# Five column bands of 64 places with rows moved between them, and one first-column chunk for two tiles, in a two-layer graph network kernel

## The chip, the cores and the metric

One core of a Trainium2 chip. The metric is the device time of one execution in microseconds, lower is better. The whole program is one launch on one core.

## The reference

```python
x = _layernorm(x + relu(adj @ (item_feat @ W_item.T + b_item) + x @ W_user.T + b_user))
d_inv_sqrt = jnp.sum(adj, axis=1) ** (-0.5)
A_norm = d_inv_sqrt[:, None] * adj * d_inv_sqrt[None, :]
x = _layernorm(x + relu(A_norm @ x @ W))
```

`adj` is 10000 x 10000 float32, 400 MB, with a value at about 0.0002 of its places and on the whole diagonal; `x` and `item_feat` are 10000 x 128. The kernel has to find the values of `adj`, and then both layers are sums of a few rows each.

## The kernel before, in words

The 10000 rows are 79 tiles of 128 (the last has 16). `adj` streams through a ring of seven pieces of 128 x 2500, four to a tile, issued by SP (`load`, L494 and L495). For each piece ACT takes the sign (`sign`, L946), and PE folds the signs: five matmuls of 500 columns with powers of two (`fold`, L710), so that after four pieces one bank holds for each row and each of 500 columns a number whose bits say in which of 20 blocks a value stands. DVE reads up to 16 such numbers per row and turns them into up to 16 codes (`find`, L1139 to L1168), codes being column numbers, largest first.

**Bands and lists.** The columns are cut into five bands (`ENDS`, in tiles: 28, 40, 53, 65, 79). Every tile of rows has a list of its entries in each band. Bands 0 to 3 have 64 places, the first columns' band (`WIDE`) 128, so that three chunks of 128 places (`CH`) hold a tile: two bands each in chunk 0 and 1, the wide band in chunk 2. `offsets` (L714, five small matmuls on PE) counts from the per-row totals `cs_all` where each row's entries start in each list. `row_steps` (L1122, DVE) makes step matrices of them, `entry_fields` (L726, PE) spreads the rows' fields over the places, and `entries` (L1170, DVE) reads off column and row of each place.

**Layer 1.** POOL gathers for each chunk the values from `adj` (`vraw`, L642) and the items' rows (`G`, L646), DVE builds scatter tables (`M`, L1207), PE multiplies (`aggregate`, L738), DVE adds the diagonal, and the projection, residual and norm follow. `y`, the scaled x1, is stored by ACT (L955).

**Layer 2** needs y of other tiles. A chunk here is a band of two neighbouring tiles (64 places each), or the wide band of one tile. A chunk whose columns are all stored may be gathered early, in the stream: a planner at the top of the function writes for each iteration at most five chunks (`early`, `EARLY`), whose gathers POOL issues (`gather_y`, L612), whose tables DVE builds (`scatter2`, L1258), whose products PE makes (`sum_chunks`, L797) and whose sums DVE adds (`add_sums`, L1266 and L1270). What is left comes after the stream in `rounds` (late chunks, L1373 and on), with the last norm and the stores.

**The order around the change** is written by hand, engine by engine, in a loop over iterations i, each of which works on several tiles:

```python
DVE:  own_diagonal(i-1), row_steps(i-2), norm(i-6), add_sums(i-2), scatter2 of early[i-1],
      find(i-1), entries(i-2), scatter(i-3), add_diagonal(i-4), residual(i-5)
PE:   fold(i,0), entry_fields(i-2), transpose_agg(i-5), fold(i,1), transposes, project(i-5),
      fold(i,2), aggregate(i-4), W1(i-6), fold(i,3), sum_chunks(i-1), offsets(i-1)
ACT:  sign(i,0), scale_y(i-7), own_rows(i-2), sign(i,1), copies, sign(i,2), copies, sign(i,3), sqrt(i-5)
POOL: early gathers of i, then values and rows of tile i-2
```

Engines run their own lists in order and meet at semaphores. ACT's last operation of an iteration is the square root of tile i-5 (L1015), which waits for the variance, DVE's last operation of its iteration i (`residual`, L1226). Afterwards nine iterations drain the pipeline, and then come the rounds. At the end a flag says whether any list was too long; if so, a dense path computes everything again.

## Time and profile before

| | |
|---|---|
| runs | 1313.78, 1314.94, 1315.1 us, median 1314.94 |
| the profiled execution | 1312.53 us, its span 1310.9 us |
| DVE busy | 1035.4 us, 79% of the span |
| PE, ACT, POOL busy | 904.3 (69%), 891.5 (68%), 742.8 us (57%) |
| mean granted TensorE clock | 0.79 |
| DMA | 443.03 MB, 338 GB/s over the span |

The first 1100 us or so are the stream of `adj` with 14 us for a tile, the rest drains the pipeline and works off the late chunks. Shares of busy time are means over these two stages, which have little in common.

### The profile page before, as it was taken

How to read it: one execution, taken by the hardware profiler on the slowest of the kernel's cores; microseconds unless marked ns; L12 is line 12 of the kernel's file. 1: busy time of each engine (PE TensorE's matmuls, PEld its weight loads, DVE VectorE, ACT ScalarE, POOL GpSimd, SP SyncE). 2: the span in 40 equal slices, each digit the busy share in tenths (PEclk: the TensorE clock that was granted, in tenths of full speed). 3: DMA queues.
4: the chain of work that ended last, by engine and by line, in shares of the span. 5: the costliest groups of instructions: out<-in, count | busy, mean ns of one | idle time of the engine just before them, and what ended most of it. 6: DMA issues, size and time to landing. Idle time of an engine off the chain costs nothing. (4 is left out here: it accounts for less than half of the span.)

```text
span 1310.9 us, 20968 instructions
## 1 busy us (share of the span) xinstructions
PE 904.3 (69%) x4587; PEld 528.9 (40%) x4587; DVE 1035.4 (79%) x5383; ACT 891.5 (68%) x1288; POOL 742.8 (57%) x912
## 2 busy tenths in 40 slices
PE   3667766677766666767667767767876787858653
PEld 1234444333333333444434434434444444435442
DVE  3587787887877777888888888988899798764796
ACT  5777787877877777667887678777777777411144
POOL 1335435445354445775566757576675677566774
PEclk9688788877778898787988889887889888565555
DMA  9999999999999999999999999999999997101143
GB/s 381 405 409 408 366 400 405 391 403 409 408 386 402 395 392 391 357 367 398 403 403 388 401 379 388 397 402 405 376 397 395 394 369 225 27 20 34 41 112 88
DMA packets 111476, 443.03 MB, mean 338 GB/s; under 512 B 23664, under 2 KB 64164, under 8 KB 71348
## 3 DMA queue, kind: packets, MB, share of 16 engines
q1 hardware_dynamic: 66004, 410.46, 78.5%
q0 software_dynamic: 22816, 20.92, 5.6%
q10 hardware_dynamic: 22528, 10.25, 2.8%
q8 instruction: 43, 0.70, 0.2%
q14 instruction: 85, 0.70, 0.1%
HBM read 441.75 MB, written 10.24 MB: 345 GB/s over the span
## 5 line engine op out<-in xcount | busy, mean ns | idle before, releaser
L946 ACT ACTIVATE signs<-arena 128x2500 bf16<-128x2500 f32 (+1 forms) x316 | 721.2, 2283 | 67.9 <-DMA arena<-in_adj_dram 55.8
L710 PE MATMUL bank<-signs,pow 128*128 128x500 bf16 (+1 forms) x1580 | 490.1, 451 | 318.5 <-ACT signs L946 316.3
L710 PEld LDWEIGHTS bank<-signs,pow 128*128 128x128 bf16 (+1 forms) x1580 | 155.4, 111 | 530.7 <-ACT signs L946 373.2
L646 POOL DMA_INDIRECT G<-in_L_gnn_item_feat_dram,jall x237 | 237.5, 1002 | 72.2 <-issue 71.9
L642 POOL DMA_INDIRECT vraw<-in_adj_dram,vix x237 | 228.0, 962 | 68.7 <-issue 64.5
L636 POOL TENSOR_TENSOR vix<-rel,tile_base 128x3 uint32<-128x3 uint32 x79 | 15.3, 194 | 290.7 <-DVE vall L1202 252.8
L612 POOL DMA_INDIRECT Gy<-y_scratch,jpair x145 | 146.2, 1008 | 47.3 <-issue 41.4
L1015 ACT ACTIVATE sq<-agg 128x2 f32<-128x2 f32 x79 | 16.0, 202 | 193.0 <-DVE agg L1226 192.7
L612 POOL DMA_INDIRECT Gy<-y_scratch,jall x78 | 78.1, 1002 | 61.1 <-PE bank L797 31.8
L797 PE MATMUL bank<-Gy,My 64*128 64x128 f32 (+1 forms) x576 | 82.8, 333 | 17.4 <-DMA Gy<-y_scratch,jpair 11.5
L738 PEld LDWEIGHTS bank<-G,M 128*128 128x128 f32 x474 | 83.4, 238 | 17.5 <-issue 7.9
L797 PEld LDWEIGHTS bank<-Gy,My 64*128 64x128 f32 (+1 forms) x576 | 64.0, 218 | 43.1 <-issue 31.1
L1217 DVE SCALAR_TENSOR_TENSOR agg<-own,diag,bank 128x129 f32<-128x129 f32 x79 | 27.5, 348 | 68.0 <-PE bank L738 67.9
L738 PE MATMUL bank<-G,M 128*128 128x129 f32 x474 | 80.8, 316 | 0.0
L1207 DVE TENSOR_SCALAR M<-iota_e,rall,vall 128x128 f32<-128x128 f32 x237 | 69.5, 354 | 3.7 <-DVE vall L1202 0.6
L1126 DVE CAST fields<-bank 128x21 bf16<-128x21 f32 x79 | 13.9, 176 | 66.0 <-PE bank L723 64.4
L1139 DVE TENSOR_REDUCE low_all<-bank 128x1 f32<-128x500 f32 x79 | 52.8, 669 | 13.3 <-PE bank L710 13.3
L946 ACT ACTIVATION_READ_ACCUMULATOR signs<-arena 128x1 f32 (+1 forms) x316 | 59.0, 187 | 0.0
L966 ACT ACTIVATE arena<-arena,sq 128x128 f32<-128x128 f32 x79 | 31.7, 402 | 38.5 <-ACT arena L960 38.5
L1024 ACT ACTIVATE arena<-arena 128x128 f32<-128x128 f32 x79 | 32.5, 482 | 34.8 <-DVE arena L1393 34.8
L765 PE MATMUL bank<-WuT,xT 128*128 128x128 f32 x158 | 50.2, 410 | 0.0
L764 PE MATMUL bank<-bias,rs 2*128 2x128 f32 x158 | 46.9, 384 | 0.0
(179 smaller groups left out, 1824.1 us busy)
## 6 DMA issues: line engine op xcount, KB each, us to landing
arena<-in_adj_dram SPq DMA_DIRECT2D x312, 1250.0 KB, 16.3
own<-in_L_gnn_item_feat_dram ACTq DMA_DIRECT2D x78, 64.0 KB
y_scratch<-arena ACTq DMA_DIRECT2D x78, 64.0 KB, 8.1
arena<-in_x_dram SPq DMA_DIRECT2D x9, 512.0 KB, 16.2
out_dram<-arena SPq DMA_DIRECT2D x18, 256.0 KB, 2.4
vraw<-in_adj_dram,vix POOLq DMA_INDIRECT x237
G<-in_L_gnn_item_feat_dram,jall POOLq DMA_INDIRECT x237
Gy<-y_scratch,jpair POOLq DMA_INDIRECT x145, 4.7
```

Source lines behind the costliest of these rows:

```text
L612: pool.indirect_dma_start(into, None, y_dram[0:known, :], bass.IndirectOffsetOnAxis(ap=index, axis=0), bounds_check=known - 1, oob_is_err= ...
L642: pool.indirect_dma_start(vraw[r][:, q:q + 1], None, adj_flat, bass.IndirectOffsetOnAxis(ap=vix[r][:, q:q + 1], axis=0)).then_inc(s_vg[r], 16)
L646: pool.indirect_dma_start(G[r][:, q, 0:D], None, item, bass.IndirectOffsetOnAxis(ap=jall[:, t * CH + q:t * CH + q + 1], axis=0), bounds_ch ...
L710: last = nc.tensor.matmul(psM[t % 2][:, 0:CW], pow2[0:n, blk, :], src[0:n, j * CW:(j + 1) * CW], start=(blk == 0), stop=(blk == NB - 1))
L738: last = nc.tensor.matmul(psG, M[t % 2][:, q, :], G[r][:, q, :], start=(q == 0), stop=(q == CH - 1))
L764: nc.tensor.matmul(psZ, rs2[:, :], bias2[:, 0:D], start=True, stop=False)
L765: nc.tensor.matmul(psZ, xT[t % 2][:, :], WuT[:, :], start=False, stop=False)
L797: return nc.tensor.matmul(into, tables[h, :], gathered[h, :], start=first, stop=last)
L946: nc.scalar.activation(signs[k % SIGN_RING][0:n, :], piece[k % ADJ_RING][0:n, :], ACT.Sign, accum_out=sgn_all[0:n, t, p:p + 1]).then_inc(s ...
L1024: nc.scalar.activation(zacc[:, t, :], xall[:, t, :], ACT.Identity, bias=nmr2[:, t:t + 1], scale=rstd2[:, t:t + 1]).then_inc(s_o, 1)
L1139: nc.vector.tensor_reduce(low_all[:, t:t + 1], m, AX_X, ALU.min)
L1207: last = nc.vector.tensor_scalar(M[t % 2][:, q, :], iota_e[:, :], rall[:, c:c + 1], vall[:, c:c + 1], ALU.is_equal, ALU.mult)
```

## The change

The bands become 18, 32, 49, 63 and 79 tiles, all with 64 places. A tile's entries in the first band then fill half a chunk, and two neighbouring tiles, an even and the odd one behind it, share that chunk in layer 1 and in layer 2. A row whose entries would go over place 64 of a band's list hands all its entries in that band to the next band of higher columns. For this PE makes running counts per band (`ranks`) and DVE corrects `cs_all` (`move_rows`), ahead of `offsets`. The planner's rules on which chunks may be taken together are simpler: per iteration only even or only odd bands, two tiles to each chunk.

The layer-1 gathers become five for two tiles and kind where there were six (values: 4 + 1 shared; rows: 4 + 1 shared). Layer 2 has 200 chunks for 239; 154 of them are planned early (before: 183), 126 in iterations up to 78 (148) and 28 from 79 on (35), and 46 are left for the rounds (56). The sums added early are 274 (209).

```diff
-    ENDS = (28, 40, 53, 65, NT)
+    ENDS = (18, 32, 49, 63, NT)
     NBD = len(ENDS)
-    WIDE = NBD - 1
+    FIRST = NBD - 1
...
+        options = []
+        for e in range(2):
+            ready = [u for u in units if u not in order and u[0] > 0 and u[0] % 2 == e
+                     and LAST_TILE[u[0]] <= i - 8 and known_at(u) <= i - 8]
+            mates = collections.Counter(u[1] for u in ready)
+            ready.sort(key=lambda u: (-mates[u[1]], u[1], -u[0]))
+            now = []
+            for u in ready:
+                tiles_now = sorted({t for v in now + [u] for t in tiles_of(v)})
+                if len(now) < EARLY and len(tiles_now) <= 2 * LSLOTS:
+                    now.append(u)
+            options.append(sorted(now, key=lambda u: (u[1], u[0])))
+        now = max(options, key=len)
...
+                n, k = (3 if closes(t) else 2), t // 2
...
+                if n == 3:
+                    pool.wait_ge(s_valp, max(k - 1, 0))
+                    pool.indirect_dma_start(vraw_p[k % 2][:, :], None, adj_flat,
+                                            bass.IndirectOffsetOnAxis(ap=vix[r][:, 2:3], axis=0)
+                                            ).then_inc(s_vgp[k % 2], 16)
...
+            def ranks(t):
+
+                pe.wait_ge(s_codes, t + 1)
+                pe.wait_ge(s_idx, t)
+                nc.tensor.matmul(psUpto, upto[:, :], cs_all[:, t, 2:NS], start=True, stop=False)
+                nc.tensor.matmul(psUpto, nupto[:, :], cs_all[:, t, 1:NBD], start=False, stop=True).then_inc(s_rank, 1)
+
             def offsets(t):
 
-                pe.wait_ge(s_codes, t + 1)
+
+                pe.wait_ge(s_move, t + 1)
                 pe.wait_ge(s_idx, t)
                 starts, ends = cs_all[:, t, 0:NBD], cs_all[:, t, 1:NS]
                 nc.tensor.matmul(psS[:, 0:NBD], before[:, :], ends, start=True, stop=False)
                 nc.tensor.matmul(psS[:, 0:NBD], nbefore[:, :], starts, start=False, stop=True)
+                nc.tensor.matmul(psTot, ones_m[:, :], ends, start=True, stop=False)
+                nc.tensor.matmul(psTot, nones_m[:, :], starts, start=False, stop=True)
...
-                for q in range(CH):
-                    last = nc.tensor.matmul(psG, M[t % 2][:, q, :], G[r][:, q, :],
-                                            start=(q == 0), stop=(q == CH - 1))
-                last.then_inc(s_agg, 1)
+                for q in range(2):
+                    nc.tensor.matmul(psG, M[t % 2][:, q, :], G[r][:, q, :], start=(q == 0), stop=False)
+                pe.wait_ge(s_Mp, k + 1)
+                pe.wait_ge(s_Gp[k % 2], 16 * (k // 2 + 1))
+                nc.tensor.matmul(psG, Mp[k % 2][h, :], Gp[k % 2][h, :], start=False, stop=True).then_inc(s_agg, 1)
...
                     fold(i, 0)
                 if live(i - 2):
-                    entry_fields(i - 2)
+                    offsets(i - 2)
                 if live(i - 5):
                     transpose_agg(i - 5)
...
                     fold(i, 2)
+                if live(i - 2):
+                    entry_fields(i - 2)
                 if live(i - 4):
                     aggregate(i - 4)
...
                     sum_chunks(i - 1)
                 if live(i - 1):
-                    offsets(i - 1)
+                    ranks(i - 1)
...
+            def move_rows(t):
+
+
+                dve.wait_ge(s_rank, t + 1)
+                link(nc.vector.tensor_tensor(in_band[:, :], cs_all[:, t, 2:NS], cs_all[:, t, 1:NBD], ALU.subtract))
+                link(nc.vector.scalar_tensor_tensor(out=moved[:, :], in0=psUpto, scalar=float(HALFP), in1=in_band[:, :],
+                                                    op0=ALU.is_gt, op1=ALU.mult))
+                nc.vector.tensor_tensor(cs_all[:, t, 1:NBD], cs_all[:, t, 1:NBD], moved[:, :], ALU.add).then_inc(s_move, 1)
...
                 for b in range(2):
-                    nc.vector.tensor_tensor(steps_m[:, 0:2, half(b, t)],
-                                            iota_e[:, 0:HALFP].unsqueeze(1).to_broadcast([P, 2, HALFP]),
-                                            psS[:, b:WIDE:2].unsqueeze(2).to_broadcast([P, 2, HALFP]), ALU.is_ge)
-                nc.vector.tensor_tensor(steps_m[:, 2, :], iota_e[:, :], psS[:, WIDE:NBD].to_broadcast([P, P]),
-                                        ALU.is_ge).then_inc(s_steps, 1)
+                    last = nc.vector.tensor_tensor(steps_m[:, 0:3 - b, half(b, t)],
+                                                   iota_e[:, 0:HALFP].unsqueeze(1).to_broadcast([P, 3 - b, HALFP]),
+                                                   psS[:, b:NBD:2].unsqueeze(2).to_broadcast([P, 3 - b, HALFP]), ALU.is_ge)
+                last.then_inc(s_steps, 1)
...
-                    nc.vector.tensor_tensor(slot[h, 0:2], entry_no[h, 0:2], psF[h, 1 + b:NF + 4 + b:NF + 2], ALU.subtract)
-                link(nc.vector.tensor_tensor(slot[:, 2:3], entry_no[:, 2:3], psF4[:, 2, 1 + WIDE:2 + WIDE], ALU.subtract))
+                    n = 3 - b
+                    nc.vector.tensor_tensor(valid[r][h, 0:n], entry_no[h, 0:n], psTot[h, b:NBD:2], ALU.is_lt)
+                    link(nc.vector.tensor_tensor(slot[h, 0:n], entry_no[h, 0:n],
+                                                 psF[h, 1 + b:2 + b + (n - 1) * (NF + 2):NF + 2], ALU.subtract))
...
+                if t % 2:
+
+                    h, of = half(FIRST, t - 1), (t - 1) * CH + 2
+                    nc.vector.tensor_copy(jall[h, t * CH + 2:t * CH + 3], jall[h, of:of + 1])
+                    nc.vector.tensor_copy(rall[h, t * CH + 2:t * CH + 3], rall[h, of:of + 1])
+                    nc.vector.tensor_copy(valid[r][h, 2:3], valid[(t - 1) % RING][h, 2:3])
+                    nc.vector.tensor_copy(rel[r][h, 2:3], rel[(t - 1) % RING][h, 2:3]).then_inc(s_idx, 1)
+                else:
+                    h = half(FIRST, t)
+                    nc.vector.tensor_scalar(rel[r][h, 2:3], rel[r][h, 2:3], float(P * N), None,
+                                            ALU.add).then_inc(s_idx, 1)
...
+            def scatter_shared(t):
+
+                r, k, c = t % RING, t // 2, t * CH + 2
+                dve.wait_ge(s_vgp[k % 2], 16 * (k // 2 + 1))
+                dve.wait_ge(s_idx, t + 1)
+                nc.vector.tensor_tensor(vall[:, c:c + 1], vraw_p[k % 2][:, :], valid[r][:, 2:3], ALU.mult).then_inc(s_valp, 1)
+                dve.wait_ge(s_valp, k + 1)
+                dve.wait_ge(s_agg, max(2 * k - 2, 0))
+                nc.vector.tensor_scalar(Mp[k % 2][:, :], iota_e[:, :], rall[:, c:c + 1], vall[:, c:c + 1],
+                                        ALU.is_equal, ALU.mult).then_inc(s_Mp, 1)
...
                 if live(i - 1):
                     own_diagonal(i - 1)
                 if live(i - 2):
-                    row_steps(i - 2)
+                    move_rows(i - 2)
                 if live(i - 6):
                     norm(i - 6)
                 if i >= 2 and early[i - 2]:
                     add_sums(i - 2)
+                if live(i - 2):
+                    row_steps(i - 2)
+                if live(i - 3) and closes(i - 3):
+                    scatter_shared(i - 3)
                 for c in early[i - 1] if i >= 1 else []:
                     dve.wait_ge(s_L2, max(c - (MRING - 1), 0))
                     scatter2(c, M2[c % MRING][:, :], s_M2)
```

How it moves instructions, first on PE, between the fourth folds of one iteration and the first of the next, around the 30th tile. Before (L710 are folds, L797 products of early chunks, L719 to L723 the offsets, L729 the entry fields):

```order
L710 MATMUL bank<-signs,pow 128x500 x5
L797 MATMUL bank<-Gy,My 128x128 x5
L719 MATMUL bank<-cs_all,before 128x5
L720 MATMUL bank<-cs_all,nbefore 128x5
L721 MATMUL bank<-cs_all,shift 128x5
L722 MATMUL bank<-cs_all,nident 128x5
L723 MATMUL bank<-codes_1,delta 128x16
L710 MATMUL bank<-signs,pow 128x500 x5
L729 MATMUL bank<-fields,steps_m 128x38 x3
```

The same place in the changed kernel, where L737 are folds, L835 products, L745 and L746 the ranks and L754 to L760 the offsets:

```order
L737 MATMUL bank<-signs,pow 128x500 x5
L835 MATMUL bank<-Gy,My 128x128 x8
L745 MATMUL bank<-cs_all,upto 128x4
L746 MATMUL bank<-cs_all,nupto 128x4
L737 MATMUL bank<-signs,pow 128x500 x5
L754 MATMUL bank<-cs_all,before 128x5
L755 MATMUL bank<-cs_all,nbefore 128x5
L756 MATMUL bank<-cs_all,ones_m 128x5
L757 MATMUL bank<-cs_all,nones_m 128x5
L758 MATMUL bank<-cs_all,shift 128x5
L759 MATMUL bank<-cs_all,nident 128x5
L760 MATMUL bank<-codes_0,delta 128x16
```

The offsets stood ahead of the next iteration's first folds and now stand behind them; two matmuls are new in them. The entry fields, still on PE, come later in the same iteration:

```order
L795 MATMUL bank<-ident,agg 128x128
L796 MATMUL bank<-ident,agg 1x128
L737 MATMUL bank<-signs,pow 128x500 x5
L787 MATMUL bank<-ident,arena 128x128
L812 MATMUL bank<-ident,arena 128x128
L802 MATMUL bank<-bias,rs 128x128
L803 MATMUL bank<-WuT,xT 128x128
L804 MATMUL bank<-WiT,aggT 128x128
L737 MATMUL bank<-signs,pow 128x500 x5
L766 MATMUL bank<-fields,steps_m 128x38 x3
```

L766 stood behind the first folds and is now behind the third. On DVE, from the end of an iteration (the diagonal, L1114) to find (L1139), before:

```order
L1114 SCALAR_TENSOR_TENSOR junk_d,diag<-arena,ident 128x128 [waits signs_written1]
L1126 CAST fields<-bank 128x21 [waits entry_fields_ready,offsets_ready]
L1127 TENSOR_TENSOR fields<-bank,fields 128x16 [waits vector_steps]
L1129 TENSOR_TENSOR steps_m<-iota_e,bank 128x2x64 x2
L1132 TENSOR_TENSOR steps_m<-iota_e,bank 128x128
L1231 RECIPROCAL scales<-sq 128x2 [waits std_ready]
L1232 TENSOR_SCALAR arena<-res,agg,scales 128x128 [waits vector_steps]
L1139 TENSOR_REDUCE low_all<-bank 128x1 [waits signs_folded3]
```

and in the changed kernel (L1159 to L1162 are `move_rows`, L1302 and L1303 the norm, L1168 to L1171 the row steps, L1276 and L1279 the shared scatter):

```order
L1159 TENSOR_TENSOR in_band<-cs_all 128x4 [waits ranks_in_bands_ready]
L1160 SCALAR_TENSOR_TENSOR moved<-bank,in_band 128x4 [waits vector_steps]
L1162 TENSOR_TENSOR cs_all<-cs_all,moved 128x4 [waits vector_steps]
L1302 RECIPROCAL scales<-sq 128x2 [waits std_ready]
L1303 TENSOR_SCALAR arena<-res,agg,scales 128x128 [waits vector_steps]
L1168 CAST fields<-bank 128x21 [waits entry_fields_ready,offsets_ready]
L1169 TENSOR_TENSOR fields<-bank,fields 128x16 [waits vector_steps]
L1171 TENSOR_TENSOR steps_m<-iota_e,bank 128x3x64
L1171 TENSOR_TENSOR steps_m<-iota_e,bank 128x2x64
L1276 TENSOR_TENSOR vall<-vraw_p,valid 128x1 [waits indices_ready,shared_values_gathered0]
L1279 TENSOR_SCALAR Mp<-iota_e,rall,vall 128x128 [waits aggregate_ready,shared_values_masked]
L1180 TENSOR_REDUCE low_all<-bank 128x1 [waits signs_folded3]
```

The row steps stood first and now come behind the moved rows and the norm (and behind `add_sums`, where an iteration has sums). ACT's list is the same as before.

## Rows read from the trace of the kernel before

**Rows 1.** Windows from tile 4's find: engines' busy us, PEclk, DMA share, GB/s

```profile
77.25:1143.36 1066.11, 768.43 (x4007) 442.03 (x4007) 877.21 (x4621) 797.10 (x1110) 613.72 (x742) 0.83 0.97 378
1143.36:1310.90 167.54, 98.53 (x440) 72.05 (x439) 120.56 (x531) 43.35 (x133) 107.10 (x108) 0.52 0.22 58
```

**Rows 2.** Waits of the whole program: total us, times, longest

```profile
ACT sq L1015 <- DVE agg L1226: 192.7, 71, 9.7
...
DVE fields L1126 <- PE bank L723: 64.4, 42, 5.8
```

**Rows 3.** Find's first operation: its line's summary, and tile 4 in DVE's timeline

```profile
L1139 DVE TENSOR_REDUCE low_all<-bank x79: 658/669/677, 26.0 to 1143.4; 128x1 f32<-128x500 f32 x79
...
77.25 0.67 DVE L1139 TENSOR_REDUCE low_all<-bank 128x1 f32<-128x500 f32 x1
```

**Rows 4.** Timeline (start, us, engine, line): DVE's last operation, ACT's sign, PE's folds

```profile
186.44 0.15 DVE L1226 TENSOR_SCALAR agg<-agg 128x1 f32<-128x1 f32 x1
...
186.74 2.27 ACT L946 ACTIVATE signs<-arena 128x2500 bf16<-128x2500 f32 x1
...
189.16 1.23 PE L710 MATMUL bank<-signs,pow 128*128 128x500 bf16 x5 [2.29 <-ACT signs L946]
...
190.22 0.23 PE L729 MATMUL bank<-fields,steps_m 128*128 128x38 bf16 x3
...
195.77 2.28 ACT L946 ACTIVATE signs<-arena 128x2500 bf16<-128x2500 f32 x1
...
271.16 2.27 PE L710 MATMUL bank<-signs,pow 128*128 128x500 bf16 x5 [3.76 <-ACT signs L946]
...
284.48 2.27 PE L710 MATMUL bank<-signs,pow 128*128 128x500 bf16 x5 [1.62 <-ACT signs L946]
286.54 0.30 PE L729 MATMUL bank<-fields,steps_m 128*128 128x38 bf16 x3
```

**Rows 5.** Timeline at 296 us: PE's offsets, DVE's row steps, norm and find

```profile
296.23 0.17 PE L719 MATMUL bank<-cs_all,before 128*128 128x5 bf16 x1
...
296.33 0.37 PE L723 MATMUL bank<-codes,delta 128*128 128x16 f32 x2
...
296.74 0.18 DVE L1126 CAST fields<-bank 128x21 bf16<-128x21 f32 x1 [1.77 <-PE bank L723]
...
297.63 0.15 DVE L1231 RECIPROCAL scales<-sq 128x2 f32<-128x2 f32 x1
...
298.09 0.67 DVE L1139 TENSOR_REDUCE low_all<-bank 128x1 f32<-128x500 f32 x1
```

**Rows 6.** DVE's timeline: early tables, find, end of its iteration, early sums

```profile
1108.50 1.10 DVE L1258 TENSOR_SCALAR My<-iota_e,rpair,vpair 128x128 f32<-128x128 f32 x4
1109.53 0.66 DVE L1139 TENSOR_REDUCE low_all<-bank 128x1 f32<-128x500 f32 x1
...
1119.24 0.15 DVE L1226 TENSOR_SCALAR agg<-agg 128x1 f32<-128x1 f32 x1
...
1120.90 1.66 DVE L1270 TENSOR_TENSOR arena<-arena,bank 128x128 f32<-128x128 f32 x8
```

**Rows 7.** DVE's timeline: the first operation of a merge and the one behind it

```profile
1104.03 0.16 DVE L1247 COPY jpair<-jall 64x2 uint32<-64x2 uint32 x1
...
1105.33 0.28 DVE L1114 SCALAR_TENSOR_TENSOR junk_d<-arena,ident 128x128 bf16<-128x128 f32 x1
```

**Rows 8.** POOL's first and last late gather of 56, and the gathers' DMA queue

```profile
1220.09 1.00 POOL L612 DMA_INDIRECT Gy<-y_scratch,jpair  x1 [0.30 <-issue]
...
1294.11 0.99 POOL L612 DMA_INDIRECT Gy<-y_scratch,jpair  x1 [0.30 <-issue]
...
q0 software_dynamic: 22816, 20.92, 5.6%
```

**Rows 9.** DVE's timeline in the rounds: two groups of eight tiles, one behind the other

```profile
1239.90 1.28 DVE L1373 TENSOR_TENSOR arena<-arena,bank 128x512 f32<-128x512 f32 x2
...
1245.81 1.27 DVE L1373 TENSOR_TENSOR arena<-arena,bank 128x512 f32<-128x512 f32 x2
```

More of the change, by code:

```diff
@@ L118, in in_turn, with known_at @@
-    def in_turn(t, chunks):
-        return sorted((c for c in chunks if t in tiles_of(order[c])), key=lambda c: place(order[c][0], t))
-    units = [(WIDE, t) for t in range(NT)] + [(b, k) for b in range(WIDE) for k in range(NP)]
+        return [t for t in (2 * unit[1], 2 * unit[1] + 1) if t < NT]
+    def known_at(unit):
+        b, last = unit[0], tiles_of(unit)[-1]
+        return last if b == FIRST else merges[merge_of[last]][1] - 1
+    units = [(b, k) for b in range(NBD) for k in range(NP)]
@@ L133, in gnn_kernel @@
+        now = max(options, key=len)
         tiles_now = sorted({t for u in now for t in tiles_of(u)})
-        now = number(tiles_now, now)
         early.append([len(order) + n for n in range(len(now))])
         order += now
-        early_sums.append([(t, in_turn(t, early[i])) for t in tiles_now])
+        early_sums.append([(t, [c for c in early[i] if t in tiles_of(order[c])]) for t in tiles_now])
     early += [[], []]
@@ L597, in gather_y @@
                 known = min((LAST_TILE[b] + 1) * P, N)
[L598 to L599 removed]
+                if b == FIRST:
+                    last = tiles_of(order[c])[-1]
+                    index = jall[:, last * CH + 2:last * CH + 3]
                 else:
```

150 lines of the change are left out of this document (76 added, 74 removed).

## The prediction

> **What bounds the kernel now.** I read the windows of the whole program first, then the waits, then the timeline of one iteration at a time, and last POOL's and DVE's timelines behind the stream. From the find of tile 4 at 77.25 us to that of tile 78 at 1143.36 us [rows 1, 3] the DMA share is 0.97 at 378 GB/s, while DVE is busy for 877.21 of 1066.11 us. That is the stream: 74 iterations, 14.41 us each, 1066.1 us in all. The remaining 167.5 us to the span's end are the tail, with a DMA share of 0.22.
>
> The stream reads as bound by the transfers, but the waits say that it has little room. ACT waits 71 times for DVE's last operation on a tile (`agg`, L1226), 192.7 us in all [rows 2]: its square root (L1015) stands between the fourth sign of one tile and the first of the next. So in 71 of 79 iterations ACT's next tile begins when DVE ends its iteration. That is harmless now, since what the first sign releases (the first five folds on PE, then L729) is not what DVE wants at the start of its next iteration. DVE wants the offsets, issued on PE ahead of those folds, and the DMA ring of seven pieces covers the rest. DVE waits only 64.4 us in 42 waits for them.
>
> **The order on PE is what the change breaks.** The offsets of tile i-2 now need the moved rows, which need the ranks. The ranks take the place of the offsets at the end of an iteration, and the offsets go behind the first five folds of the next one. DVE's `row_steps` waits for them. The round is now closed: DVE's last operation, ACT's square root and first sign, PE's five folds, PE's offsets, DVE's row steps, find, entries, and DVE's last operation again. Its length per tile, from rows, with T as the end of L1226. Small DVE operations are estimates from two rows: 12 copies of a merge take 1.30 us [rows 7], some 0.1 us each, and four row-step operations 0.89 us [rows 5], some 0.2 us each, which I also take for one that the next waits for.
> - T to the start of the folds: L1226 ends at 186.59, the sign starts at 186.74 for 2.27 us, with the square root before it, and the fold starts at 189.16 [rows 4]. That is 2.57 us.
> - Five folds. PE's next matmul starts 1.06 us after their start at full clock (189.16 to 190.22) and 2.06 us at half clock (284.48 to 286.54) [rows 4]. The rows differ in what PE did before: after 2.29 us idle they took 1.23 us, after 3.76 us idle 2.27 us [rows 4]. ACT's fourth sign ends at 198.05, which is T + 11.5 us [rows 4], PE's fourth folds and the ranks at about T + 13, and DVE ends its round at T + 15 or 16; with 2.57 us more to wait PE is then idle for some 5 us where it has no sums. I take half clock for the 47 iterations with at most two early chunks, and full clock for the 27 where six to ten early products fill that gap.
> - Offsets: from the start of the first small matmul at 296.23 to DVE's row steps at 296.74 is 0.51 us for five, which start 0.025 us apart (296.23 to 296.33) [rows 5]. Seven stand there now: 0.57 us.
> - Row steps: 296.74 to 297.63 is 0.89 us [rows 5]. The wide third comparison goes (0.20 us of it) and the others grow to three and two blocks (+0.08): 0.77 us.
> - The shared scatter: one small product and one table for two tiles. A table is 0.26 us within a series, 1.10 us for four [rows 6], the small one 0.2 us with its link: 0.25 us per tile.
> - Find to the end of L1226: 1109.53 to 1119.39 is 9.86 us [rows 6]. One of three tables of M goes (-0.26). `entries` saves a link (-0.08) and pays four one-column copies and a link in every second tile (+0.23): 9.75 us.
>
> The sum is 2.57 + 1.06 + 0.57 + 0.77 + 0.25 + 9.75 = 14.97 us at full clock and 15.97 us at half. What used to stand at the start of DVE's iteration, the diagonal, norm (0.46 us, 297.63 to 298.09 [rows 5]) and up to eight sums (1.66 us [rows 6]), lies beside the wait, and so do the three new operations of `move_rows` (about 0.5 us): together 1.3 to 2.9 us against 4.2. They cost nothing. If the wait for the offsets were gone, move_rows would cost its 0.5 us.
>
> Outside the sum stand the tables of early chunks, built between the row steps and the find: the planner's lists give 126 within the stream (148 before) and 0.26 us each, 33 us. A merge takes 1.30 us (1104.03 to 1105.33), eight of them 10 us.
>
> **The stream**: 47 x 15.97 + 27 x 14.97 + 33 + 10 = 1198 us, against 1066: plus 132 us. With every fold at full clock it is 1151 (plus 85), with every one at half 1225 (plus 159). A further wait is possible: the entry fields now come behind the third folds, and at half clock PE reaches them about when DVE has finished find. Its bounds are 0 and 1 us a tile, the latter from five folds at half clock instead of full. I take 0, being nearer to the rows in which folds two and three follow each other without a wait, and keep up to 40 us for the range.
>
> The Trainium skill (TensorE: Matmul & The Clock Gate, "Loop structure matters more than you think") holds that a PE which waits between its batches runs the next at half clock, and its "Back-to-back issue gap" gives N/1.2 GHz against N/2.4 GHz plus 2.5 ns, so 2.08 against 1.06 us for five of 500 columns. The trace agrees (2.06 and 1.06 us). By that page alone the change, which lengthens PE's wait ahead of the first folds, would be charged with half clock in every iteration, plus 159 us in place of plus 132.
>
> **Transfers.** The software queue's gathers take 5.6% of the span for 713 gathers [rows 8], 0.10 us each. In the stream 79 + 22 fewer are issued, 10 us of DMA time. The round is longer than what DMA needs, so this is worth nothing. It would be worth 10 us if the round did not bind.
>
> **The tail.** POOL issues without a pause: 56 late gathers from 1220.09 to 1294.11 us, 1.32 us apart [rows 8]. The lists give 28 early ones in the last iterations for 35, and 46 late ones for 56: 17 fewer, 22 us. DVE needs 5.91 us per group of eight tiles (1239.90 to 1245.81 [rows 9]), ten groups 59 us, where POOL then needs 46 x 1.32 = 61. The two come level, and DVE also counts its faults first, after the last sums, which move up only with the early gathers. So not all of the 22 arrives: minus 20 us, between minus 12 and minus 25.
>
> **The sum** against the profiled execution: 1310.9 + 132 - 20 = 1423 us of span. Its own time lies 1.6 us above its span, and the median of the runs 2.4 us above that: 1427 us. A measurement of this kernel tells some 0.2% from no change, 2.6 us.
>
> **Rivals.**
> 1. *The round does not bind, DMA does.* The DMA share of 0.97 speaks for it, 71 waits of ACT for DVE against it. The order shows no way for PE to reach the offsets before the first sign. It would be faster: 10 us of transfers and 20 us of tail, 1285 us. This ends on the other side, and it decides if DVE's row steps come no later than now. The Trainium skill (Perfetto Trace Analysis, "Identifying Performance Opportunities") says to improve the most-contended engine, which by the shares is DMA, and to expect the gain there; by it this rival would be the forecast.
> 2. *DVE's own work binds, not the wait.* DVE gains about 0.5 us a tile: 10 us if only the 20 fullest iterations feel it, 40 us if all do, and the tail gives 20 back: 1305 to 1335 us. For it speaks that the offsets' wait may be shorter than I have it, if ACT and PE run ahead; against it the square root, which ACT cannot pass.
> 3. *The change doesn't do what it says*: a list of over 64 entries raises the flag and sends the program down its dense path, which reads the 400 MB of adj twice more. At the stream's 378 GB/s [rows 1] that is over 2100 us more. Counting the reference's adj by the bands and the move rule gives at most 64 in any list (and 170 moves of a row), so it stays away.
>
> **How the numbers follow.** The closed round has 0.88, rival 1 0.06, rival 2 0.05, rival 3 below 0.01. Within the round the time goes from 1310.9 + 85 - 25 + 4 = 1375 us to 1310.9 + 159 + 40 - 12 + 4 = 1502 us. The ends of both are unlikely together; the range of 8 in 10 is 1362 to 1482 us. Faster by over 0.2%: rival 1 and the low end of rival 2, 0.07. Same: 0.01. Slower: 0.92.
>
> **What would show it.** In the profile after, DVE's first operation of row steps should stand behind "PE small matmul" waits in nearly every iteration, 1 to 4 us each and 150 to 250 us in all (64.4 now). The interval between two finds should be 15 to 17 us, the DMA share in the stream 0.85 to 0.9, ACT's wait for data near nothing. The tail from the find of tile 78 should be 143 to 156 us, with 46 late gathers. If the finds are 14 us apart and the share stays at 1.0, the forecast is wrong at its first step.

## The result, and the profile after

The changed kernel takes **1510.45 us** (median of 4 runs, 1508.88 to 1520.79) against 1315.02 us (median of 4, 1313.78 to 1317.0) for the kernel before on the same chip: ratio 1.150, 95% interval 1.145 to 1.155. It is slower, as forecast, but by 195 us in place of 112, and lies outside the range of 1362 to 1482 us.

The windows of the changed kernel, cut at the find of tile 4 and of tile 78 as in [rows 1] (the columns are the same):

```profile
core 0: us, PE busy (x) PEld busy (x) DVE busy (x) ACT busy (x) POOL busy (x), PEclk, DMA share, GB/s
83.18:1368.03 1284.85, 869.44 (x4334) 465.24 (x4334) 898.55 (x4941) 797.30 (x1108) 517.09 (x645) 0.76 0.81 313
1368.03:1509.40 141.37, 82.25 (x405) 60.95 (x405) 115.85 (x534) 43.20 (x132) 89.99 (x92) 0.52 0.25 68
```

The stream grew from 1066.1 to 1284.9 us, the tail shrank from 167.5 to 141.4, and the find of tile 4 comes 5.9 us later than before. The DMA share in the stream fell from 0.97 to 0.81: the transfers no longer bind. DVE is busy for 898.6 of 1284.9 us, so its work alone does not bind either. The waits of the whole program (total us, times, longest):

```profile
POOL vix L651 <- DVE vall L1262: 583.6, 73, 11.6
ACT sq L1047 <- DVE agg L1297: 452.7, 79, 10.2
...
DVE fields L1168 <- PE bank L760: 254.7, 76, 4.7
...
DVE vall L1276 <- DMA vraw_p<-in_adj_dram,vix: 66.0, 38, 5.4
```

ACT's square root waits 452.7 us for DVE (192.7 in [rows 2]) and DVE's row steps 254.7 us for PE's offsets (64.4). The fourth row has no counterpart before: the shared scatter (L1276) waits in every second iteration for the gather of the shared values. Two rounds in the timeline (start, us, engine, line, idle before in brackets), the first with the shared scatter, the second without:

```profile
536.98 0.18 POOL L651 TENSOR_TENSOR vix<-rel,tile_base 128x3 uint32<-128x3 uint32 x1 [9.15 <-DVE vall L1262]
...
538.57 0.15 DVE L1297 TENSOR_SCALAR agg<-agg 128x1 f32<-128x1 f32 x1
...
538.87 2.27 ACT L978 ACTIVATE signs<-arena 128x2500 bf16<-128x2500 f32 x1
...
540.28 0.94 POOL L663 DMA_INDIRECT vraw_p<-in_adj_dram,vix  x1 [0.30 <-issue]
541.29 2.27 PE L737 MATMUL bank<-signs,pow 128*128 128x500 bf16 x5 [4.12 <-ACT signs L978]
...
543.35 0.21 PE L754 MATMUL bank<-cs_all,before 128*128 128x5 bf16 x1
...
544.18 0.18 DVE L1168 CAST fields<-bank 128x21 bf16<-128x21 f32 x1 [4.17 <-PE bank L760]
...
546.88 0.16 DVE L1276 TENSOR_TENSOR vall<-vraw_p,valid 128x1 f32<-128x1 f32 x1 [1.85 <-DMA vraw_p<-in_adj_dram,vix]
...
547.59 0.67 DVE L1180 TENSOR_REDUCE low_all<-bank 128x1 f32<-128x500 f32 x1
...
556.79 0.15 DVE L1297 TENSOR_SCALAR agg<-agg 128x1 f32<-128x1 f32 x1
...
559.50 2.27 PE L737 MATMUL bank<-signs,pow 128*128 128x500 bf16 x5 [4.13 <-ACT signs L978]
...
562.39 0.18 DVE L1168 CAST fields<-bank 128x21 bf16<-128x21 f32 x1 [3.81 <-PE bank L760]
...
563.16 0.67 DVE L1180 TENSOR_REDUCE low_all<-bank 128x1 f32<-128x500 f32 x1
...
567.54 2.29 PE L737 MATMUL bank<-signs,pow 128*128 128x500 bf16 x5
...
569.63 0.30 PE L766 MATMUL bank<-fields,steps_m 128*128 128x38 bf16 x3
...
569.97 0.16 DVE L1218 TENSOR_TENSOR valid<-entry_no,bank 64x3 f32<-64x3 f32 x1 [1.18 <-PE bank L766]
...
574.09 0.15 DVE L1297 TENSOR_SCALAR agg<-agg 128x1 f32<-128x1 f32 x1
```

The predicted round can be followed row by row: DVE's last operation ends at 538.72, the folds start at 541.29, the offsets at 543.35, the row steps at 544.18. Then come two waits that the sum did not hold. The shared values, the third gather in POOL's list, are there only at 546.88, which holds up the find (1.85 us). POOL began this list at 536.98, when DVE's scatter right behind the entries let it. In the next round the third folds end late and the entry fields behind them hold up the entries (1.18 us). The two rounds take 18.2 and 17.3 us.

### The profile page after: what moved, and what is told of

Its sections match the earlier page's. It is cut to its first block and busy times, and to the rows that moved or that the text cites. A ratio compares the mean times of both kernels' runs of the same rounds, so it can differ in the third digit from the quotient of the medians.

```text
span 1509.4 us, 22031 instructions
## 1 busy us (share of the span) xinstructions
PE 998.4 (66%) x4903; PEld 544.1 (36%) x4903; DVE 1053.2 (70%) x5707; ACT 894.0 (59%) x1288; POOL 627.2 (42%) x809
## 5 line engine op out<-in xcount | busy, mean ns | idle before, releaser
L737 PE MATMUL bank<-signs,pow 128*128 128x500 bf16 (+1 forms) x1580 | 545.3, 492 | 321.5 <-ACT signs L978 319.6
L737 PEld LDWEIGHTS bank<-signs,pow 128*128 128x128 bf16 (+1 forms) x1580 | 166.7, 117 | 559.0 <-ACT signs L978 373.7
L1047 ACT ACTIVATE sq<-agg 128x2 f32<-128x2 f32 x79 | 16.1, 203 | 452.7 <-DVE agg L1297 452.7
L651 POOL TENSOR_TENSOR vix<-rel,tile_base 128x2 uint32<-128x2 uint32 (+1 forms) x79 | 15.0, 190 | 633.3 <-DVE vall L1262 583.6
L1168 DVE CAST fields<-bank 128x21 bf16<-128x21 f32 x79 | 14.2, 179 | 254.7 <-PE bank L760 254.7
L667 POOL DMA_INDIRECT G<-in_L_gnn_item_feat_dram,jall x158 | 158.4, 1003 | 48.5 <-issue 47.3
L658 POOL DMA_INDIRECT vraw<-in_adj_dram,vix x158 | 152.5, 965 | 52.7 <-issue 52.2
L745 PE MATMUL bank<-cs_all,upto 128*128 128x4 bf16 x79 | 13.2, 167 | 93.9 <-DVE rel L1241 59.8
L835 PE MATMUL bank<-Gy,My 64*128 64x128 f32 x616 | 61.9, 328 | 7.7 <-DMA Gy<-y_scratch,jpair 2.4
L775 PE MATMUL bank<-G,M 128*128 128x129 f32 x316 | 63.4, 330 | 0.0
L835 PEld LDWEIGHTS bank<-Gy,My 64*128 64x128 f32 x616 | 50.5, 220 | 29.1 <-issue 25.3
L778 PE MATMUL bank<-Gp,Mp 64*128 64x129 f32 x158 | 40.5, 338 | 23.0 <-DMA Gp<-in_L_gnn_item_feat_dram,jall 22.8
L1276 DVE TENSOR_TENSOR vall<-vraw_p,valid 128x1 f32<-128x1 f32 x40 | 6.5, 161 | 66.0 <-DMA vraw_p<-in_adj_dram,vix 66.0
L1267 DVE TENSOR_SCALAR M<-iota_e,rall,vall 128x128 f32<-128x128 f32 x158 | 47.8, 345 | 3.0 <-DVE vall L1262 0.2
L745 PEld LDWEIGHTS bank<-cs_all,upto 128*128 128x128 bf16 x79 | 7.7, 97 | 116.4 <-issue 115.3
L775 PEld LDWEIGHTS bank<-G,M 128*128 128x128 f32 x316 | 49.0, 222 | 0.0
```

Of the source, the lines that this page charges most:

```text
L658: pool.indirect_dma_start(vraw[r][:, q:q + 1], None, adj_flat, bass.IndirectOffsetOnAxis(ap=vix[r][:, q:q + 1], axis=0)).then_inc(s_vg[r], 16)
L667: pool.indirect_dma_start(G[r][:, q, 0:D], None, item, bass.IndirectOffsetOnAxis(ap=jall[:, t * CH + q:t * CH + q + 1], axis=0), bounds_ch ...
L737: last = nc.tensor.matmul(psM[t % 2][:, 0:CW], pow2[0:n, blk, :], src[0:n, j * CW:(j + 1) * CW], start=(blk == 0), stop=(blk == NB - 1))
L775: nc.tensor.matmul(psG, M[t % 2][:, q, :], G[r][:, q, :], start=(q == 0), stop=False)
L778: nc.tensor.matmul(psG, Mp[k % 2][h, :], Gp[k % 2][h, :], start=False, stop=True).then_inc(s_agg, 1)
L835: return nc.tensor.matmul(into, tables[h, :], gathered[h, :], start=first, stop=last)
```

## The experiments

Unless said, a kernel has one time, so differences of less than some 6 us are not read: the kernel before spread over 1312.4 to 1320.5 us in 7 runs, and c2 gave 1297.4 us in one run and a median of 1303.3 in six others. "Stream" is the time from the start of tile 4's find to that of tile 78's, "tail" the rest of the span, both read in DVE's timeline of one profiled run. The short labels are explained one by one below the table.

| kernel | time | stream | tail |
|---|---|---|---|
| before | 1315.0 | 1066.1 | 167.5 |
| b2 (fields moved) | 1473.4 | 1230.3 | 164.3 |
| b3 (offsets moved) | 1471.4 | 1222.0 | 167.3 |
| b1 (both moved) | 1507.4 | 1258.2 | 167.3 |
| the changed kernel | 1510.5 | 1284.9 | 141.4 |
| a1 (offsets ahead of the folds) | 1496.4 | 1271.2 | 141.4 |
| d1 (changed kernel, matmuls ahead of the folds) | 1494.0 | 1266.4 | 141.1 |
| a2 (shared scatter late) | 1470.5 | 1247.1 | 141.0 |
| a3 (shared values gathered first) | 1469.7 | 1246.0 | 141.0 |
| f2 (gather left) | 1502.0 | 1275.1 | 142.4 |
| f1 (third fold left) | 1467.9 | 1243.7 | 140.9 |
| e1 (neither left) | 1441.0 | 1214.8 | 142.4 |
| g1 (e1, matmuls ahead of the folds) | 1403.7 | 1178.0 | 140.9 |
| c1 (round opened, gather left) | 1392.7 | 1169.4 | 142.6 |
| a6 (round short) | 1317.4 | 1095.9 | 142.4 |
| c2 (round opened, gather early) | 1303.3 | 1078.1 | 142.6 |
| h1 (c2, shared scatter behind the find) | 1300.7 | 1079.6 | 142.2 |

**The order alone, in the kernel before: b1, b2, b3.** b1 gives the kernel before the change's order and nothing else:

```diff
                 if live(i):
                     fold(i, 0)
                 if live(i - 2):
-                    entry_fields(i - 2)
+                    offsets(i - 2)
...
                     fold(i, 2)
+                if live(i - 2):
+                    entry_fields(i - 2)
...
-                if live(i - 1):
-                    offsets(i - 1)
```

and on DVE `row_steps(i - 2)` goes behind the norm and the sums.

> The kernel before with the order alone: offsets behind the next iteration's first folds, entry fields behind the third, row steps behind norm and sums; bands, chunks and gathers stay. If the closed round (DVE's last operation, ACT's square root and sign, five folds, offsets, row steps) is the cause, a tile takes 2.57 + 2.06 + 0.51 + 0.89 + 9.86 = 15.9 us at half clock, and the time is about 1470 us (1400 at full clock). If DVE's added work or the shared chunk is the cause, the time stays at 1315 us. Anything between says what share of the loss of 195 us the order has.

Measured: 1507.4 us. In the kernel before, the order alone costs 192 us, nearly the 195 of the whole change, and the rival that the new work does all of it is out. That the new work has a loss of its own, which the shorter tail and an overlap conceal, came out below. The 37 us over the expected 1470 are not in the first closed round alone: DVE's entries wait 43.8 us for the entry fields here. b2 moves only the entry fields, b3 only the offsets and row steps (with the entry fields behind the second fold).

> The kernel before (1315) with only the entry fields of tile i-2 moved from behind the first fold of iteration i to behind its third; the offsets stay at the end of iteration i-1, so the row steps and the find wait for no fold of the same round. Theory (the offsets' place alone closes the round): the find starts at once, the entries are reached 6 us after the round's start and wait some 3 us for the third fold, the round stays near the 14.4 us that it has: 1315 to 1345. Rival (the two moves share the loss alike): 1400 or more, with DVE's wait at the entries for the fields' matmul above 150 us in all.

> The kernel before (1315) with the offsets of tile i-2 behind the first fold of iteration i, the row steps behind norm and sums, and the entry fields behind the second fold, ahead of the transposes: the other half of the change's order, without the third fold. Theory (two closed rounds, each too long by itself): this is the round through the first fold alone, 15.0 us at full clock and 16.0 at half: 1400 to 1445. Rival (only the entry fields' place costs, as the order with the fields behind the third fold alone took 1473): 1315 to 1340.

The theories of both runs fell. b2 took 1473.4 us: the entry fields' place, which was to cost at most 30 us, costs 158 alone, and DVE's entries wait 289.0 us for them, as the rival had it (over 150). b3 took 1471.4, over both its theory (up to 1445) and its rival. The two moves cost 158 and 156 us alone and 192 together. In b2's timeline:

```profile
541.83 0.15 DVE L1226 TENSOR_SCALAR agg<-agg 128x1 f32<-128x1 f32 x1
...
544.54 1.23 PE L710 MATMUL bank<-signs,pow 128*128 128x500 bf16 x5 [3.83 <-ACT signs L946]
...
548.27 2.27 PE L710 MATMUL bank<-signs,pow 128*128 128x500 bf16 x5 [1.87 <-ACT signs L946]
...
552.63 2.29 PE L710 MATMUL bank<-signs,pow 128*128 128x500 bf16 x5
...
554.71 0.30 PE L729 MATMUL bank<-fields,steps_m 128*128 128x38 bf16 x3
...
555.05 0.32 DVE L1176 TENSOR_TENSOR slot<-entry_no,bank 64x2 f32<-64x2 f32 x2 [5.90 <-PE bank L729]
...
559.06 0.15 DVE L1226 TENSOR_SCALAR agg<-agg 128x1 f32<-128x1 f32 x1
```

This is a second closed round. DVE's last operation lets ACT begin a tile; the third sign, the third folds and the entry fields come 12.7 us after it (541.98 to 554.71), and the entries and all that DVE has behind them 4.5 us later: 17.23 us a tile. In b3's timeline, the first round:

```profile
541.31 0.15 DVE L1226 TENSOR_SCALAR agg<-agg 128x1 f32<-128x1 f32 x1
...
544.07 2.25 PE L710 MATMUL bank<-signs,pow 128*128 128x500 bf16 x5 [5.95 <-issue]
...
546.11 0.21 PE L719 MATMUL bank<-cs_all,before 128*128 128x5 bf16 x1
...
546.89 0.18 DVE L1126 CAST fields<-bank 128x21 bf16<-128x21 f32 x1 [4.61 <-PE bank L723]
...
547.79 0.67 DVE L1139 TENSOR_REDUCE low_all<-bank 128x1 f32<-128x500 f32 x1
...
557.44 0.15 DVE L1226 TENSOR_SCALAR agg<-agg 128x1 f32<-128x1 f32 x1
```

It is 16.13 us long, and of the 78 intervals between finds 36 are 16.0 to 16.2 us: close to the predicted round at half clock (15.97, or 15.9 with the old kernel's work, as b1's expectation has it). The total is over what b3 was expected to take: 59 of 73 first folds in the stream ran at half clock and only 10 at full, and rounds with a merge or early tables took some 17.4.

**One part put back in the changed kernel: a1, a2, a3.** a1 puts `offsets(i - 2)` ahead of `fold(i, 0)`. a2 builds the shared scatter behind the entries, just ahead of `scatter(i - 3)`, and a3 moves the gather of `vraw_p` ahead of the two of `vraw` in POOL's list.

> The changed kernel with the offsets ahead of the first folds, nothing else moved. The closed round is cut, so the wait of DVE's row steps for PE (255 us) should fall below 100 us. If it alone is the cause the time comes to about 1300 us. If the shared value gather is a second bound, every second iteration keeps its 18 us, since that gather lands about 8 us after DVE's last operation wherever the row steps stand, only the others come down from 15.6 to 13 or 14 us, and the time is about 1380 us with the wait for that gather grown from 66 to over 150 us.

> The changed kernel with DVE's shared scatter behind the entries, beside the tile's own scatter, instead of ahead of the find. The wait of 66 us for the gather goes as in the run before it, but PE's aggregate of the even tile now waits for a table that DVE writes just ahead of add_diagonal: up to 1 us in every second iteration comes back there. 1460 us expected; 1450 if that wait is hidden, 1490 or more if PE's later folds feel it.

> The changed kernel with POOL's gather of the shared values issued ahead of the tile's two others, some 2.5 us sooner. If DVE's wait for it (66 us in 38 waits, 1.7 us each) lies on the path, it goes and the time falls by about 60 us to 1450 us, every second iteration from 18.5 to 16.8 us. If it is hidden behind the round, the time stays at 1510 us.

a1 took 1496.4 us, 14 less, and missed both expected figures (1300 and 1380). Its finds are mostly 11.4 to 15 and 18 to 24 us apart in turn: the rounds without the shared scatter became shorter, but the others longer. Its DVE waits, to be held against those of the changed kernel above:

```profile
DVE vall L1276 <- DMA vraw_p<-in_adj_dram,vix: 194.6, 40, 7.4
DVE valid L1218 <- PE bank L766: 110.8, 36, 5.3
...
DVE fields L1168 <- PE bank L760: 7.1, 18, 0.9
```

The predicted wait is gone (254.7 to 7.1), and the two others take its place: 66.0 to 194.6 us for the shared values, 8.3 to 110.8 us for the entry fields. Three waits stood one behind the other in the same list, and the first hid most of the other two. a2 and a3 remove only the wait for the shared values (0.4 and 3.0 us are left), each in its own way, and each gives 40 us (1470.5 and 1469.7), 10 and 20 less than expected: DVE's wait for the entry fields grew from 8.3 to 34.5 and 60.9 us.

**The two left-out causes, one at a time: e1, f1, f2.** e1 takes both away and leaves the closed round that the prediction worked out: a2's and a3's edits, and

```diff
                     fold(i, 1)
+                if live(i - 2):
+                    entry_fields(i - 2)
...
                     fold(i, 2)
-                if live(i - 2):
-                    entry_fields(i - 2)
```

f1 is e1 with the entry fields behind the third fold again, f2 is e1 without a2's and a3's edits.

> The changed kernel with the offsets left behind the first fold, but the entry fields behind the second one, ahead of the transposes, the shared values gathered first and their scatter behind the entries: the two causes that the prediction left out are taken away, and the closed round that it worked out stays. Theory: the predicted round of 15.0 to 16.0 us, 1395 to 1440 in all. Rival (the loss hangs on the third fold alone): 1340 or less.

> As e1_fields_behind_second_fold (1441), but the entry fields back behind the third fold, where the change has them; the shared values' gather stays harmless. Against 1441 this prices the third fold alone. Theory (the two causes overlap: both hold the same DVE queue in the same round): about 1470, as either gather edit alone left (1470, 1471), so 29 us for the third fold and 40 for the gather on top. Rival (they add up, each some 35): 1476 or more.

> The changed kernel with only the entry fields moved behind the second fold; the shared values are gathered third and their scatter stands ahead of the find, as in the change. Against 1441 this prices the gather alone: its wait is 1.7 us in every second round in the changed kernel, 66 us, of which the rest of the round can give some back. Theory: 1480 to 1505. Rival (the third fold is the greater cause and the gather hides once it is gone): 1441 to 1460.

e1 took 1441.0 us, the upper end of its theory, f1 1467.9, f2 1502.0, the changed kernel 1510.5. The third fold alone costs 27 us, the gather alone 61, both 69.5: they overlap by some 18 us. The first theory of f1 and of f2 holds. f2's shared scatter waits as in the changed kernel:

```profile
DVE vall L1276 <- DMA vraw_p<-in_adj_dram,vix: 71.1, 39, 3.9
```

and its finds are in turn mostly 15.6 and 17.4 to 19.3 us apart, the iterations without and with the shared scatter. In e1 that wait is gone. What remains is the wait of the row steps, and one for the ranks. On PE the third product of the aggregate stands ahead of the ranks and now waits for the late scatter (third row):

```profile
DVE fields L1168 <- PE bank L760: 189.8, 63, 4.8
DVE in_band L1159 <- PE bank L746: 66.6, 35, 3.5
...
PE bank L778 <- DVE Mp L1279: 118.5, 37, 4.8
```

**The clock: d1, g1.** d1 is the changed kernel, g1 is e1, each with

```diff
+            def keep_busy(t):
+                pe.wait_ge(s_mread, max(t - 1, 0))
+                for _ in range(14):
+                    nc.tensor.matmul(psM[t % 2][:, 0:256], ones_m[:, :], pow2[:, 0:2, :], start=True, stop=True)
...
                 if live(i):
+                    if i > 2:
+                        keep_busy(i)
                     fold(i, 0)
```

> The changed kernel with 14 matmuls of 256 columns on constants ahead of every first fold from iteration 3 on, into the bank that the fold then overwrites; the engine stands idle there for 4 us now. Theory (the first fold's five matmuls, at half clock in nearly every round, are in the closed round): the first fold takes 1.3 instead of 2.27 us, the round is 1.0 us shorter 74 times, 1436. If every second round is set by the shared values' gather instead, half of that: 1473. Rival (the clock is no part of the loss, or the matmuls hold the fold up themselves): 1510 or more.

> As e1_fields_behind_second_fold (1441, rounds of 14.8 to 16.3) with 14 matmuls on constants ahead of each first fold, so that its five run at full clock: in the changed kernel that gave 16 us only, where other waits stood in the round. Theory (here the first fold is in the one closed round left): the round falls to 14.8 to 15.1, 50 to 70 us less, 1371 to 1391. Rival (the clock does not set the round): 1430 or more.

d1 took 1494.0 us: 16 less, under both theories' 37 and 74. The rounds without the shared scatter mostly took 14.3 to 15.6 us, but the others still some 18 to 20: the wait for the shared values grew from 66.0 to 83.2 us. g1 took 1403.7, 37 less than e1, between theory and rival. Its timeline:

```profile
540.60 1.69 PE L744 MATMUL bank<-pow,ones_m 128*128 128x256 bf16 x14
...
542.59 1.23 PE L737 MATMUL bank<-signs,pow 128*128 128x500 bf16 x5 [0.30 <-ACT signs L985]
...
544.22 0.18 DVE L1175 CAST fields<-bank 128x21 bf16<-128x21 f32 x1 [1.42 <-PE bank L765]
```

The matmuls on constants fit into the wait, the first folds take 1.23 in place of 2.27 us, and the mean granted clock rises from 0.755 to 0.820. So the half clock is in the round. For the expected 50 to 70 us nearly every first fold of e1 would have had to run at half clock, but only 46 of 73 in the stream did (g1: 3). From the start of the folds to that of the offsets e1's 73 rounds take 124.5 us in all and g1's 86.8, from the offsets to the row steps 65.8 and 45.1. These 58 us did not all arrive: from DVE's last operation to the folds g1 takes 209.0 us in place of 193.3, and from find to DVE's last operation 5 us more. A third of g1's intervals between finds are 14.8 to 15.2 us, about the predicted 14.97.

**Repairs: c1, c2, a6, h1.** c1 opens the round again and keeps all the work of the change: on PE the ranks go ahead of the early sums, the offsets again to the end of the iteration and the entry fields behind the first folds; on DVE the rows are moved at the end of the iteration:

```diff
                 if live(i):
                     fold(i, 3)
+                if live(i - 1):
+                    ranks(i - 1)
                 if i >= 1:
                     sum_chunks(i - 1)
                 if live(i - 1):
-                    ranks(i - 1)
+                    offsets(i - 1)
...
                     merge(merge_of[i - 3])
+                if live(i - 1):
+                    move_rows(i - 1)
```

c2 is c1 with a2's and a3's edits. a6 leaves the round closed but short: offsets ahead of the first fold, entry fields right behind it, a2's and a3's edits. h1 is c2 with the shared scatter between find and entries.

> The changed kernel with the order opened again, everything else of the change kept: the ranks ahead of the early sums, the rows moved as DVE's last step of the iteration, the offsets as PE's last step, the entry fields back behind the first fold. Theory of two causes: the wait for the fields' matmul goes (224 to 243 us in the changed kernel and its variants), but the shared values' gather, third in its queue, lands 8 us after the round's start and the shared scatter now stands for it some 5 us in every second round: 1400 to 1480. Rival (the closed order is the only cause): 1285 to 1320.

> As c1_rows_moved_at_end, and the shared values are gathered ahead of the two others and their scatter built behind the entries. Both theories: 1275 to 1320, the finds 13.9 to 14.6 us apart, the tail near 145 us; the transfers bind the stream (DMA share 0.88 or more). Above 1340 a third cause is missing.

> The changed kernel with the offsets ahead of the first fold and the entry fields right behind it, the shared values gathered ahead of the others and their scatter built behind the entries; rows are still moved at the start of DVE's iteration. The round is still closed but holds only the move, the offsets, the row steps and the work from find to residual, 12.4 to 13.3 us, under the 14 us that the transfers need. Theory: 1290 to 1320, as c2_at_end_shared_early (1297). Rival (a closed round of any length is lost, since the ranks and offsets wait at the head of PE's queue): 1380 or more.

> The kernel of c2_at_end_shared_early again, timed: one look gave 1297.4 against 1316.0. Stream as the kernel before (its transfers bind both), tail 26 us shorter by the 17 gathers and merges of the change: ratio 0.985 to 0.989, faster by over 0.2%. If the single look was luck, 0.998 to 1.002.

> As c2_timed (1303, ratio 0.990), with the shared scatter between the find and the entries in place of behind the entries: DVE's diagonal step waits 83 us in all for the third product of the aggregate there, which waits for this scatter. Theory (part of that is on the path): 1288 to 1300. Rival (transfers bind the stream, so nothing comes of it): within 0.3% of 1303.

c1 took 1392.7 us, a little under its theory, with finds in turn mostly 11 to 14 and 16 to 20 us apart: the round is open, and the shared gather holds it (154.8 us of waits; without them, in c2, 89 us less). c2 took 1297.4 in one run; the median of six others is 1303.3 us (1297.6 to 1308.0) against 1315.6, ratio **0.990, interval 0.988 to 0.993**. That is 1% faster than the kernel before and 14% faster than the changed one, if a little less than expected (0.985 to 0.989). a6 took 1317.4, within its theory but some 14 us over c2. h1 took 1300.7 (median of 4), ratio 0.987, interval 0.983 to 0.992, which overlaps c2's. It lies just over its theory and within its rival: whether the finer place gains anything is open. DVE's waits in c2 as timed:

```profile
DVE agg L1288 <- PE bank L778: 82.4, 51, 4.2
DVE in_band L1159 <- PE bank L746: 36.1, 54, 4.0
...
DVE fields L1168 <- PE bank L760: 2.7, 5, 0.7
```

## Why the prediction was right or wrong

- **What bounds the kernel, and that the order closes a round**: right. b1 shows the loss without any of the change's work, c2 the change's work without the loss.
- **The closed round's terms**: right in shape, one of them short. In the timeline after: to the folds 2.57 us (predicted 2.57), folds to offsets 2.06 (2.06 at half clock), offsets to row steps 0.83 (0.57), row steps 0.77 (0.77, 562.39 to 563.16), find to the end of L1297 9.35 (9.75, 547.59 to 556.94). The sum is 15.58 us without the shared scatter, and f2's rounds without it are 15.6. The offsets' 0.57 us was worked out from a round at full clock: the granted clock is 1.00 at 296 us in the kernel before, and 0.50 from 543.35 to 544.18 in the changed one. Means over the stream, in us a tile, worked out from the timelines of 73 of the 74 rounds:

| | predicted | changed kernel | e1 | g1 |
|---|---|---|---|---|
| DVE's last operation to the folds | 2.57 | 2.56 | 2.65 | 2.86 |
| folds to offsets | 1.69 | 1.98 | 1.71 | 1.19 |
| offsets to row steps | 0.57 | 0.83 | 0.90 | 0.62 |
| row steps to find, with early tables | 1.47 | 2.29 | 1.19 | 1.19 |
| find to DVE's last operation, with merges | 9.89 | 9.71 | 9.94 | 10.02 |
| all | 16.19 | 17.37 | 16.39 | 15.88 |

(Half clock is taken for 47 of the 74 iterations in the column "predicted". The shared scatter is in the fourth row in the first two columns and in the fifth in e1 and g1.) With the left-out causes gone, e1 took 1441 us, 14 from the forecast, though not term by term: the offsets cost 24 us more, find to the last operation 14 less (with the shared scatter's 0.25 us a tile counted there).
- **The step that failed: "The shared scatter ... 0.25 us per tile".** The price was its two DVE operations, and the wait ahead of them was never asked for. The step added a gather third in POOL's list, needed ahead of the find of the next iteration; from its issue at 540.28 to the scatter at 546.88 are 6.6 us, and POOL's list of the round starts only behind DVE's entries (536.98). In the stream DVE waits 60.2 us for it, 0.82 us of the 17.37 a tile. Taken alone it costs 61 us (f2 against e1); taken out of the changed kernel it gives 40 (a2, a3), since the third fold then holds.
- **"A further wait is possible ... I take 0"**: the bound of 0 to 1 us a tile was wide enough, the value was not. With the work of the change the third fold alone costs 27 us (f1 against e1), beside the gather 8 us (changed kernel against f2, little over what single runs can tell). That it looks small there is an accident of the other waits: in the kernel before the same move costs 158 us (b2), some 2 us a tile. The prediction followed one chain around the round, and named the second, from ACT's third sign to the entries, only to put it at nothing.
- **The clock mix**: mis-sized in the changed kernel. The prediction gave half clock to 47 of 74 iterations; 64 of 73 first folds ran at it, 4 in part and 5 at full, some 21 us more than the sum has. The early products did not help: of the 26 rounds for which it took full clock, 23 ran at half. In e1, without the two left-out waits, 46 of 73 ran at half and the term is right (1.71 for 1.69), but by luck in the choice: half clock came in 34 of the 47 rounds for which it was taken, and in 12 of the other 26. The Trainium skill (TensorE: Matmul & The Clock Gate, "Loop structure matters more than you think") would have charged it in every iteration. The changed kernel's trace nearly agrees with that (64 of 73), e1's does not (46 of 73).
- **Norm, sums and moved rows cost nothing beside the wait**: right for the changed kernel, where 242.7 us of waiting for the offsets are left behind them in the stream. c2's stream is 12 us above that of before, with the moved rows in DVE's open time (36.1 us of waits for the ranks); the prediction had named their 0.5 us a tile, but no run separates this part.
- **Transfers worth nothing**: right (share 0.81, forecast 0.85 to 0.9). ACT waits 13.0 us for data.
- **The tail**: -26 us for -20, 141.4 us against a forecast of 143 to 156, so just past its bounds. One reading is slightly off: 56 gathers from 1220.09 to 1294.11 us have 55 intervals of 1.35 us, not 1.32.
- **Signs to watch**: the wait of the row steps was to be 150 to 250 us (254.7), the finds 15 to 17 us apart (mostly 15.6 to 16.9 in turn with 17.3 to 20). The upper figure was the sign that something further was in the round.
- **The rivals**: rival 1 said that without the wait the change gives 1285 us. c2 is this case, 1303: the tail came, the 10 us of transfers did not, though its stream has nearly the DMA share and rate of before (0.95 at 373 GB/s, before 0.97 at 378). Whether rival 2's DVE work took them is not shown. The most-contended engine by its share, DMA, told nothing of this change: a fall of its share was the effect.

From 1427 to 1510 us the account is: the stream +87, the find of tile 4 +6, the tail -6, and -3, since the median lies only 1 us over the profiled span, where the prediction added 4. By terms the +87 are 61 for the row steps to the find (the wait for the gather), 21 for the folds' clock, 19 for the offsets at half clock and -13 for find to the last operation, in which 8 us of waits, mostly for the third fold, stand. By experiments 70 of them go with the two left-out waits (e1), a part of it by the clock, since the folds of e1 ran at full clock more often.

## What to carry to other kernels

When a step moves in one engine's list, write down every chain that now leads around the loop through that engine, and price each; here there were three, and a sum over one of them left 70 us out. For a new transfer ask first when it lands and who stands for it, then what its consumer costs. If removing the largest wait gives little, look at which other waits grew by what it lost (a1), and remove them together: with all the work of the change kept, moves in the lists of PE, DVE and POOL (c2) turned 195 us of loss into 12 us of gain.

## What the runs showed of the hardware

- The idle time ahead of a batch does not tell its clock. In b2 five folds took 1.23 us behind 3.83 us of idle, and the next five 2.27 us behind 1.87 us of idle; the changed kernel's took 2.27 us behind 4.12. The prediction's split into full and half rested on such idle times and on the products ahead of them, and it missed in the changed kernel (64 of 73 at half for 47 of 74).
- Work of no use can pay. In g1, 14 matmuls on constants ahead of the folds took 1.69 us where the engine stood idle, and the program became 37 us shorter (one run of each kernel); in d1, with another wait in the round, 16.
- A wait in DVE's list hides those behind it: in a1, 248 us of one wait went and 231 us of two others came.
- The small matmuls follow the clock too. From the start of the seven of the offsets to DVE's row steps are 0.83 us at a granted clock of 0.50, and 0.57 in the median round of g1, where the folds ran at full clock.
